# Rolling the projections over the pair borders, two softmax bounds in pair 0, and plain loads of its weights

## What was changed

Of pair 0 the prologue now computes Q0, Q1, all of K and V0 to V3. Block `g` begins with V4 to V7 of its own pair and goes on with Q, K and V0 to V3 of pair `g + 1`; block 0 also takes Q2, Q3 and their norms, and block 7 now has two groups of V. Pair 0 has one bound for rows 0 to 63 and a second for rows 64 to 127. `STEPS` is as it was, `STEPS0` is new. The weights of pair 0 were loaded by GpSimd's casting DMA in its iteration 2; they now come as f32 on the queue of x, behind its eighth tile, and GpSimd casts them in iteration 5. Later weight loads are issued in the midst of a block, and the lists' matmuls of block 7 stand four rows later.

```diff
-LOOP = 21
+LOOP = 20
...
-        seq = [("Q", k), ("K", k), ("K", 4 + k), ("V", k), ("NQ", k), ("NK", k), ("V", 4 + k), ("NK", 4 + k)]
-        for j in range(4):
-            at[7 + 4 * k + j] = seq[2 * j:2 * j + 2]
-    at[15] = [("Q", 2), ("K", 2)]
-    at[16] = [("K", 6), ("V", 2)]
-    at[17] = [("NQ", 2), ("NK", 2), ("Q", 3, 0, CUT)]
-    at[18] = [("NK", 6), ("K", 3, 0, CUT), ("K", 7, 0, CUT)]
-    at[19] = [("NQ", 3, 0, CUT), ("NK", 3, 0, CUT), ("NK", 7, 0, CUT)]
-    at[19] += [(kind, i, CUT, 512) for kind, i in (("Q", 3), ("K", 3), ("K", 7), ("NQ", 3), ("NK", 3), ("NK", 7))]
-    at[20] = [("V", 3), ("V", 6), ("V", 7)]
+        at[7 + 4 * k] = [("Q", k), ("K", k)]
+        at[8 + 4 * k] = [("K", 4 + k), ("V", k)]
+        at[9 + 4 * k] = [("NQ", k), ("NK", k), ("NK", 4 + k)]
+    at[15] = [("K", 2)]
+    at[16] = [("K", 6), ("NK", 2)]
+    at[17] = [("K", 3, 0, CUT), ("K", 7, 0, CUT), ("NK", 6)]
+    at[18] = [("NK", 3, 0, CUT), ("NK", 7, 0, CUT)]
+    at[18] += [(kind, i, CUT, 512) for kind, i in (("K", 3), ("K", 7), ("NK", 3), ("NK", 7))]
+    at[19] = [("V", 2), ("V", 3)]
...
+def twos_of(block):
+    def of(g, *names):
+        return [(g, tuple((kind, i) for i in ii)) for kind, ii in names]
+    own = of(block, ("V", (4, 5)), ("V", (6, 7)))
+    if block == NP - 1:
+        return own
+    g = block + 1
+    rest = of(g, ("Q", (0, 1)), ("Q", (2, 3)), ("K", (0, 1)), ("K", (2, 3)), ("K", (4, 5)), ("NQ", (0, 1)),
+              ("K", (6, 7)), ("NK", (0, 1)), ("V", (0, 1)), ("NK", (2, 3)), ("V", (2, 3)))
+    if block == 0:
+        own += of(0, ("Q", (2, 3)))
+        rest = rest[:1] + of(0, ("NQ", (2, 3))) + rest[1:4] + of(1, ("RT", (0,))) + rest[4:]
+    return own + rest
...
-STEPS0 = ("33334333340333343333403333433334"
-          "02712022333340333343333403333422"
-          "22710033334333340220333344444022"
-          "03712033333402203333422222222022")
+STEPS0 = ("66444440444444440444444440444444"
+          "22402203333444440333343333404444"
+          "42271002203333433334022044443333"
+          "40220712033333340220333343333400")
...
@@ sync: the loop over the tiles of x
+                if i == 7:
+                    for k, w_h in enumerate((wq_h, wk_h, wv_h)):
+                        sy.dma_start(out=wst[:, k * 1024:(k + 1) * 1024], in_=w_h[0]).then_inc(s_wl, 16)
...
@@ gpsimd: the loop over the tiles of x
-                if i == 2:
-                    load_w(0)
+                if i == 5:
+                    ge.wait_ge(s_wl, 48)
+                    for k in range(3):
+                        ge.tensor_copy(out=wqkv[0][:, k * 1024:(k + 1) * 1024],
+                                       in_=wst[:, k * 1024:(k + 1) * 1024]).then_inc(s_wc, 1)
...
@@ gpsimd: the blocks
-                if g + 2 < NP:
-                    ge.wait_ge(s_F, pos_last[g] + 1)
-                    load_w(g + 2)
                 for c in range(72):
                     ge.wait_ge(s_P, 128 * g + (7 * c // 4 if g < NP - 1 else 5 * c // 3) + 1)
+                    if g + 2 < NP and c == (26 if g == 0 else 18):
+                        ge.wait_ge(s_F, pos_last[g] + 1)
+                        load_w(g + 2)
...
@@ tensor
-                        te.wait_ge(s_w[0], 48)
+                        te.wait_ge(s_wc, 3)
...
-                if g == NP - 1 and 24 <= r < 32:
-                    lists((r - 24) // 2)
+                if g == NP - 1 and 28 <= r < 36:
+                    lists((r - 28) // 2)
...
@@ scalar: the exps
-                    se.wait_ge(s_ng, g + 1)
+                    se.wait_ge(s_ng, g + 1 if g == 0 else g + 2)
+                if n == 64:
+                    se.wait_ge(s_ng, 2)
...
-                              bias=negm[g % 2][:, :], scale=0.125).then_inc(s_P, 1)
+                              bias=(negm2 if 64 <= n < 128 else negm[g % 2])[:, :],
+                              scale=0.125).then_inc(s_P, 1)
```

More of the change, by code:

```diff
@@ L68, in ends, with all_twos, index_all @@
     return key[2:] if len(key) > 2 else (0, 512)
[L71 to L84, removed]
+def twos_of(block):
[11 more added lines that the diff above has]
+    return own + rest
 def n_units(kind):
     return 8 if kind in ("Q", "K", "V") else 1
[L91 to L98, removed]
+N_FIRST = sum(len(keys) for keys in prologue_groups().values())
+def all_twos():
+    return [x for block in range(NP) for x in twos_of(block)]
+def index_all():
+    idx = [{} for _ in range(NP)]
+    for i in range(LOOP):
+        for key in prologue_groups().get(i, []):
+            idx[0][key] = len(idx[0])
+    f = N_FIRST
+    for g, two in all_twos():
+        for key in two:
+            idx[g][key] = f
+            f += 1
+    return idx, f
 STEPS = ("22712023333400333343333403333422"
@@ L135, in out_plan, with fill_plan @@
     return plan
-def fill_plan(g):
+def fill_plan(block):
     plan, r = [[] for _ in range(128)], 0
-    table = STEPS if g else STEPS0
-    for two in twos_fill(g + 1):
+    table = STEPS if block else STEPS0
+    for g, two in twos_of(block):
         for phase in range(2):
@@ L149, in fill_plan @@
                     both = h % 2 == 0 and take >= 2
-                    plan[r].append((two, phase, h // 2, 2 if both else h % 2))
+                    plan[r].append((g, two, phase, h // 2, 2 if both else h % 2))
                     h += 2 if both else 1
@@ L153, in fill_plan @@
                 r += 1
-            assert h == 2 * n_units(two[0][0])
+            assert h == 2 * n_units(two[0][0]), (block, two, phase, r, h)
         assert r == 128 or table[r] == "0", r
@@ L251, in build @@
         spare = tiny[:, at0 + 14:at0 + 15]
+        negm2 = tiny[:, at0 + 15:at0 + 16]
         mk = part(1)
@@ L275, in build @@
         xtf = [sb(st_a, f"xtf{j}", D, F32) for j in range(2)]
+        wst = sb(st_a, "wst", 3072, F32)
         st_a.close()
@@ L439, in build @@
         s_xns = [sem(f"s_xns{j}") for j in range(2)]
+        s_wl = sem("s_wl")
+        s_wc = sem("s_wc")
         s_w = [sem(f"s_w{j}") for j in range(2)]
@@ L502, in build @@
         b_out = sem("b_out")
-        idx = [index_of(g) for g in range(NP)]
-        plans = [fill_plan(g) for g in range(NP - 1)]
-        n_groups = base_of(NP)
+        idx, n_groups = index_all()
+        fills = [row for block in range(NP) for row in fill_plan(block)]
         pos_last = {g: max(idx[g].values()) for g in range(NP)}
@@ L513, in build @@
         out_ve, out_se, n_ve, n_se = {}, {}, 0, 0
[L514 to L532, removed]
+        for key, f in sorted(idx[0].items(), key=lambda kv: kv[1])[:N_FIRST]:
+            if key[0] in ("Q", "K"):
+                n_se += 1
+                out_se[f] = n_se
+            else:
+                n_ve += 1
+                out_ve[f] = n_ve
@@ new lines, in build @@
+        for g, two in all_twos():
+            n_ve += 1
+            for key in two:
+                out_ve[idx[g][key]] = n_ve
+        done_at = {}
+        for n in range(128 * NP):
+            for g, two, phase, u, part in fills[n]:
+                if (phase, u) == (1, n_units(two[0][0]) - 1) and part:
+                    done_at.setdefault(n, []).append((g, two))
+        squares = {}
+        for k in range(2):
+            for j, key in enumerate((("NQ", k), ("NK", k), ("NK", 4 + k))):
+                squares[0, key] = 3 * k + j + 1
@@ L535, in squares_upto @@
+        squares[0, ("NK", 2)] = 7
+        squares[0, ("NK", 6)] = 8
+        squares[0, ("NK", 3, 0, CUT)] = 9
+        squares[0, ("NK", 7, 0, CUT)] = 10
+        squares[0, ("NK", 3, CUT, 512)] = 11
+        squares[0, ("NK", 7, CUT, 512)] = 12
+        squares[0, ("NQ", 3)] = 13
+        for g in range(1, NP):
+            for j, key in enumerate((("NQ", 1), ("NK", 1), ("NK", 3))):
+                squares[g, key] = 13 + 3 * (g - 1) + j + 1
         def squares_upto(g, key):
-            kind, i = key[:2]
@@ L537, in squares_upto @@
-            if g == 0:
-                return 3 * (i % 4) + (1 if kind == "NQ" else 2 if i < 4 else 3) + (3 if ends(key)[0] else 0)
-            return 15 + 3 * (g - 1) + (1 if kind == "NQ" else 2 if i < 2 else 3)
+            return squares[g, key]
         def square_slot(g, key):
             kind, i = key[:2]
-            if g == 0:
+            if g == 0 and f"{kind}{i}" not in ("NQ2", "NQ3"):
                 return 0 if kind == "NQ" else 1 if i < 4 else 2
@@ L961, in step @@
                     if phase == 0:
-                        te.wait_ge(s_E, out_ve[idx[g][two[0]] - 1])
+                        before = idx[g][two[0]] - 1
+                        if before in out_ve:
+                            te.wait_ge(s_E, out_ve[before])
+                        else:
+                            te.wait_ge(s_E0, out_se[before])
+                        if g and two[0] == ("Q", 0):
+                            te.wait_ge(s_w[g % 2], 48 * (g // 2 + g % 2))
                         if kind in ("NQ", "NK"):
@@ L1070, in _ @@
                     project(key)
```

(55 more changed lines are left out.)

## The program it belongs to

```python
xn = layernorm(x)                                   # (4, 4096, 1024)
Q, K, V = proj(xn, Wq, bq), proj(xn, Wk, bk), proj(xn, Wv, bv)   # 16 heads of 64
attn = softmax(einsum('bhqd,bhkd->bhqk', Q, K) / 8)
a = layernorm(relu(einsum('bhqk,bhkd->bhqd', attn, V) @ Wo + bo))
e = argmax(softmax(xn @ Wr.T))                      # one of 8 experts per token
f = layernorm(gelu(xn @ W1[e] + b1[e]) @ Wo2 + bo2 + xn) * gamma + beta
out = x + a + f
```

## The kernel as it stood

| quantity | value |
|---|---|
| median of 3 runs | 1702.21 us (1699.4 to 1702.54) |
| profiled execution, its own time | 1701.96 us |
| profiled execution, span of the slowest core (core 3) | 1700.3 us |
| ScalarE (ACT) busy, 255 to 1029 us | 126.3 to 128.7 of each 129 us |
| TensorE (PE) busy, 255 to 1029 us | 124.5 to 125.7 of each 129 us |
| first exp, third exp, last exp start | 115.63, 121.66, 1157.1 us |
| ScalarE idle just ahead of the third exp | 3.90 us |
| PE busy, 40 to 100 us | 53.1 of 60 us |
| granted clock, 100 to 110 and 110 to 120 us | 0.89 and 0.60 |

### Profiler output for the unedited kernel

The page is one execution under the profiler, slowest core; times in us unless marked ns, Lnnn a source line. Parts: engine busy times, 40 slices in busy tenths (PEclk is TensorE's granted clock), DMA queues, the critical chain, the costliest instruction groups (busy, mean ns, idle before and its releaser), DMA issues.

```text
span 1700.3 us, 43911 instructions; the slowest of 8 cores (1690.6 to 1700.3 us)
## 1 busy us (share of the span) xinstructions
PE 1605.8 (94%) x16133; PEld 965.8 (57%) x16133; DVE 820.1 (48%) x1532; ACT 1274.6 (75%) x1490; POOL 577.9 (34%) x875
## 2 busy tenths in 40 slices
PE   4889999999999999999999998999899999999995
PEld 3665655564565565565555564454666666666662
DVE  5732444664343353453452453467355454546644
ACT  4769999999999999999999999996533332332220
POOL 3433333333333223223222222342444344444310
PEclk8989999999999999999999999999999999999998
DMA  8527668657656556556555558986876566665621
GB/s 233 191 39 138 132 123 146 135 94 117 95 88 93 76 74 93 76 77 89 77 75 75 77 75 151 164 163 201 263 275 216 195 204 219 210 208 189 194 104 48
DMA packets 66805, 233.37 MB, mean 137 GB/s; under 512 B 14944, under 2 KB 17632, under 8 KB 57376
## 3 DMA queue, kind: packets, MB, share of 16 engines
q0 software_dynamic: 51328, 181.72, 51.9%
q1 hardware_dynamic: 14688, 48.44, 9.0%
q10 hardware_dynamic: 576, 0.32, 0.1%
HBM read 293.34 MB, written 96.99 MB: 230 GB/s over the span
## 4 chain that ended last, share of the span: by engine, by line
PE 75%; ACT 14%; issue 4%; DVE 4%; DMA 2%; another core or an unknown queue 0%; ACTq 0%; DVEq 0%; SPq 0%; POOL 0%; POOLq 0%
PE accAB L1104 18%; PE zp L872 14%; PE yp L885 13%; ACT P L1389 13%; PE sc L1093 11%; PE fbAB L984 8%; PE fbAB L991 4%; PE yp L1248 2%; DMA xt<-xseq 2%; PE fbAB L933 1%; PE fbAB L1148 1%; PE yp L912 1%; PE fbAB L940 1%; DVE V L1544 1%; DVE tiny L1556 1%
## 5 line engine op out<-in xcount | busy, mean ns | idle before, releaser
L1389 ACT ACTIVATE P<-sc,tiny 128x1024 bf16<-128x1024 f32 x1024 | 1031.6, 1218 | 11.1 <-PE sc L1093 10.8
L1104 PE MATMUL accAB<-P,V 64*128 64x512 bf16 x4096 | 619.9, 376 | 6.0 <-issue 1.6
L772 POOL DMA_DIRECT2D w1bf<-w_c x512 | 252.4, 494 | 605.7 <-ACT P L1389 600.9
L1093 PE MATMUL sc<-QT,KT 64*128 64x512 bf16 x2048 | 404.0, 378 | 23.1 <-ACT P L1389 16.4
L1298 ACT ACTIVATE hT<-zp,b1s 128x256 bf16<-128x256 f32 (+6 forms) x256 | 118.0, 462 | 234.5 <-PE zp L872 206.7
L872 PE MATMUL zp<-xeT,w1r 128*128 128x256 bf16 (+6 forms) x2048 | 274.8, 279 | 4.5 <-ACT hT L1298 4.4
L1104 PEld LDWEIGHTS accAB<-P,V 64*128 64x128 bf16 x4096 | 225.1, 93 | 79.9 <-issue 29.3
L885 PE MATMUL yp<-wo,hT 128*128 128x512 bf16 x1024 | 257.7, 379 | 0.0
L872 PEld LDWEIGHTS zp<-xeT,w1r 128*128 128x128 bf16 x2048 | 199.6, 98 | 88.0 <-issue 5.6
L1093 PEld LDWEIGHTS sc<-QT,KT 64*128 64x128 bf16 x2048 | 124.8, 93 | 207.9 <-issue 186.3
L984 PE MATMUL fbAB<-xnT,wqkv 64*128 64x512 bf16 (+1 forms) x1664 | 223.0, 335 | 0.8 <-DVE V L1544 0.6
(11 more groups left out here) (200 smaller groups left out, 1220.2 us busy)
## 6 DMA issues: line engine op xcount, KB each, us to landing
w1bf<-w_c POOLq DMA_DIRECT2D x512, 128.0 KB, 3.4
xt<-xseq SPq DMA_DIRECT2D x32, 512.0 KB, 4.6
xr<-xseq SPq DMA_DIRECT2D x16, 512.0 KB, 5.4
wo2bf<-wo_c POOLq DMA_DIRECT2D x64, 128.0 KB, 3.3
wo<-wo2bf SPq DMA_DIRECT2D x16, 512.0 KB, 6.4
res_scr<-rt SPq DMA_DIRECT2D x13, 512.0 KB, 5.1
xn_scr<-xo SPq DMA_DIRECT2D x16, 256.0 KB, 4.6
wqkv<-wq_c POOLq DMA_DIRECT2D x8, 256.0 KB, 4.4
```

The costliest lines, as they stand in the source:

```text
L772: ge.dma_start(out=w1bf[k * 128 + 32 * j:k * 128 + 32 * (j + 1), :], in_=w1_h[k][32 * j:32 * (j + 1)]).then_inc(s_w1c[k % 4], 16)
L1093: ins = te.matmul(sc[n % 2][:, h * 512:(h + 1) * 512], KT[g % 2][h * 64:(h + 1) * 64, c * 128:(c + 1) * 128], QT[g % 2][h * 64:(h + 1) * 6 ...
L1104: return te.matmul(acc[h][:, :], V[(n // 128) % 2][lo:lo + 64, c * 192 + h * 64:c * 192 + h * 64 + 128], P[n % 7][lo:lo + 64, h * 512:(h + ...
L1389: se.activation(out=P[n % 7][:, :], in_=sc[n % 2][:, :], func=AF.Exp, bias=negm[g % 2][:, :], scale=0.125).then_inc(s_P, 1)
```

## On the chip

New time over old: 1.0026, so close to no change.

The changed kernel takes 1707.91 us in the median of 20 runs (1702.07 us the shortest), the kernel before 1705.16 us in 20. The ratio is 1.0026, 95% interval [1.0015, 1.0037]: slower by about 4.4 us, where 8 us less was forecast. It is read beside the profiled execution before, 1700.3 us.

What follows compares the result with a forecast made beforehand. The prediction took ScalarE's exps to bound the kernel from the third on. Exps starting 10 us earlier, less 2.2 us in block 0, gave about 8 us saved: 1694.5 us, range 1689 to 1700.

Steps and rivals of the forecast that it cites:

- the sum: Whole kernel: exps start 10 us earlier, less 2.2 us given back in block 0, about 8 us faster.
- ScalarE sets the pace from the third exp on: Attention: 1024 exps busy 1031.6 us, idle only 11.1 us between, about 1.01 us each, so its length is fixed.
- The start comes 10 us earlier: Prologue to sustained exps: 7.5 us from work removed before the first score, 2.5 us from less V work behind it.
- the 7.5 us: Ahead of the first score: 5.3 us for Q2, V2, Q3, 1.5 us for V4, V5, 0.7 us for the shorter tail.
- The last part: Behind the first scores: two groups of V replace three, which took 7.50 us; ScalarE waits a third less, 2.5 us.
- no change was taken for that: Prologue weight load: keeps its bytes and roughly its place, x already waits 11.51 us for DMA, so no change.
- Block 0 was to give back 2.2 us: First 32 rows of block 0: 120 half units against 100, 20 times 0.11 us, 2.2 us lost.
- Later blocks keep their table: Blocks after block 0: table unchanged and block 7 has room for V, so no cost was counted.
- The strongest way to the other side: Prologue and block 0: weight load delays the loop 8 us, block 0 loses 5 us, about 1705 us; slower 0.08.
- The clock: Prologue loop, experiments' rival: TensorE pauses without projections, clock halves; added work shrinks loop to 41 to 43.5 us.

## Afterwards

### Why the prediction was wrong

**The main cause** of the slower kernel is the order of three small groups in the prologue. A norm is one matmul of 0.4 us that sums the squares of a group of Q or K; VectorE then takes its maximum. The change emptied two prologue iterations and moved the norm that stood in each into the iteration before, behind two others. With three norms and two PSUM banks, TensorE waits for VectorE's maximum of the first (2.25 us on core 3), and VectorE then waits for TensorE. Putting that norm back into an iteration of its own, with no other edit, took the kernel from 1.0026 [1.0015, 1.0037] to 0.9989 [0.9977, 1.0002] of the time before, and the start of the sustained exps (the third exp, from which on they follow each other almost without a gap) from 115.4 to 110.9 us (119.2 before the change). The two values come from two chips, each with the kernel before measured beside it. The second cause is a denser block 0: it and block 1 took 5.0 us more, of which the sum held 2.2. The Trainium skill, in "Trainium Architecture — The Big Picture", section "Inside one NeuronCore", says that the engines run their own instruction streams and synchronize only through semaphores; the trace agrees, and shows what follows: a matmul of 0.4 us that waits holds back every matmul behind it in its stream. "Perfetto Trace Analysis" of the Trainium skill, section "Matmuls", advises to rotate independent matmul groups through PSUM banks, so that the evacuation of one overlaps the next; here two banks did that for two norms and not for the third (2.25 us idle).

**What the sum said, point by point.**

- That ScalarE sets the pace from the third exp on was right for blocks 2 to 7, whose stage from exp 257 to the last took 775.3 us before and 774.9 after. It was not right for block 0 after the change, where TensorE was the slower engine.
- "The start comes 10 us earlier": 7.5 us from work taken out ahead of the first scores and 2.5 us from one group of V less behind them. It was 3.8 us. The failed step is the 7.5 us, of which 2.0 came. It priced only the TensorE work that was removed, and took the order of what was left as free: the loop from the eighth to the sixteenth tile was to become 1.5 us shorter and became 3.0 us longer. A further 1.6 us were lost ahead of the eighth tile, where single executions of the same code differ by up to 1.7 us; behind the sixteenth 6.6 us came for 6.0 counted. With the one norm moved the start came 8.3 us earlier, so the sum of removed work was nearly right in size; but the loop gave 0.5 us of its 1.5 even then. The last part was 1.7 us instead of 2.5. Its price, a third of the 7.50 us that three groups of V took on core 3, was read from a stretch partly at half clock (2.50 us a group; 1.80 at full clock after the change).
- The weights of pair 0 now come as plain loads on the queue of x, and no change was taken for that. The DMA wait came a tile pair earlier, 12.56 us at 19 us instead of 11.51 us at 28 us on core 3. Put back alone, the old load (GpSimd's casting DMA, earlier) brought the third exp 0.4 us forward and the ratio to 1.0 [0.9983, 1.0017]. Small at most, and not settled.
- Block 0 was to give back 2.2 us in its first 32 rows, as its table puts more half units of projection between them. It was 2.2 us, from 30.6 to 32.7 between the third and the 33rd exp. That it fits is in part luck: the old table's first 32 digits add up to 96 and not 100, which at 0.11 us each gives 2.6. And the count stopped there. The denser table runs on, and rows 32 to 127 lost 1.8 us more. Over the whole table the half units beyond three in a row are 64 against 31 before, at 0.11 us each 3.6 us, an estimate; 4.0 were measured. With 43% of the projection matmuls between block 0's rows left out, the block took 128.1 us instead of 132.5, so the loss is TensorE's. A row with four half units takes 1.10 us, against an exp each 1.01 us.
- "Later blocks keep their table", thus cost nothing: block 1 took 1.0 us more. Its loss is in the rows around 229, about 350 us into the span. There a norm of K waits on VectorE's copy of the group before, which stands behind the lists and biases that VectorE works off. On core 0 this wait was 1.22 us before and 1.77 after. The granted clock dropped at that place on three cores before and on seven after. With the unused matmuls added in the prologue only three cores dropped there, and block 1 lost 0.4 us. This was seen in the traces and not tested by an edit.
- The strongest way to the other side was set at the weight load: 8 us of delay from it and 5 us lost in block 0, about 1705 us. That this is near the measured time is luck. The loop was indeed delayed, but by 3.0 us and by the order of the norms; the 5 us came, in blocks 0 and 1 together.
- The forecast started from a median of three runs, 1702.21 us. Over 20 runs the kernel before took 1705.16, so 3 us of the distance lie in the start value.

**The clock** was a rival that looked good: between 50 and 100 us it fell to half speed (1.2 instead of 2.4 GHz) twice on every core, and on none before the change. With 32 unused matmuls added to each empty iteration, core 3's clock stayed at 1.00 from 50 to 80 us, yet its step over the three norms took 5.8 us (6.5 with the drop, 4.7 before the change), and the ratio stayed at 1.0032 [1.0016, 1.0047]. That ratio alone would not rule the clock out, as the added matmuls cost time themselves; the steps do. In the changed kernel itself, without added work, the eight such steps whose clock fell only after the norm took 5.8 to 5.9 us, and the eight whose clock fell before or with it 6.4 to 6.5. With the norm moved and no work added, it was 1.00 from 50 to 100 us on that core, and all eight cores together had 2 drops there instead of 16. The drop came with the wait and made it dearer (eight transposes 1.90 us instead of about 1.0; about 0.7 of the 2.9 us in all, an estimate from the steps with and without an early drop), but was no cause of its own.

### What to carry to other kernels

When work is taken out of a software pipeline, price what the remaining groups now wait for, not only the work that went: count the banks against the groups of one iteration, and follow each reader in its own engine's order. Two matmuls of 0.4 us, each put one iteration too early, cost 0.37% of the whole kernel. And where more work is put between the rows of a loop, sum it over all rows: here the rows in which TensorE took longer than the exp cost 4.0 us, and the lighter rows gave back about 0.2 us of it.

### What the runs showed of the hardware

A fallen granted clock marked the place of a wait and was not its cause. With unused matmuls in the idle iterations there were 10 drops instead of 16 and the kernel was no faster (1.0032 against 1.0026), while removing the wait left 2 drops and returned the time (0.9989). Also, 1.5 MB of plain f32 loads and the casting DMA of the same data held x up almost equally long: one wait of 12.56 and one of 12.53 us on core 3, and one step between tiles of 8.7 and 8.4 us in the mean of cores, where the steps beside it took 4.1 to 4.6. They differed in when.
